# An attention and feed-forward kernel on eight cores: value products moved behind the second dense product of each unit, and two steps of VectorE swapped

### Which function is being tuned?

```python
# x: (32, 2048, 1024) f32; Wq, Wk, Wv, Wo: (1024, 1024); w_gate, w_up: (4096, 1024); w_down: (1024, 4096)
def attn(x, Wq, Wk, Wv, Wo):                      # 16 heads of 64
    q, k, v = proj(Wq), proj(Wk), proj(Wv)
    scores = einsum('bnsd,bntd->bnst', q, k) * scale
    mask = abs(i - j) <= 128, row 0 and column 0 all True
    out = softmax(where(mask, scores, -inf)) @ v
    return out @ Wo.T
def ffn(x, w_gate, w_up, w_down):                 # bitlinear: int8-like activations, ternary weights
    return bitlinear(silu(bitlinear(x, w_gate)) * bitlinear(x, w_up), w_down)
x = x + layernorm(attn(layernorm(x), Wq, Wk, Wv, Wo))
x = x + layernorm(ffn(layernorm(x), w_gate, w_up, w_down))
```

### What was edited?

On TensorE the value products of the unit before are issued behind the unit's `v` or `wo` product and no longer between the `qk` product and it. On VectorE `norm_av` comes behind the copy that empties the `v` product into `Vt`; in units 2 and 3 there is no such copy, and the order there is as before. Instructions, operands and buffers are otherwise the same.

```diff
@@ tensor_a
                 mm.then_inc(sem["fill"], 1)
-            if u > 0 and is_tile(T):
-                values(T, u - 1)
-            if u == 0 and is_tile(T - 1):
-                values(T - 1, 3)
             if u < 2 and is_tile(p):
                 n = fill["v", p, u]
...
                                    start=(hc == 0), stop=(hc == HC - 1))
                 mm.then_inc(sem["fill"], 1)
+            if u > 0 and is_tile(T):
+                values(T, u - 1)
+            if u == 0 and is_tile(T - 1):
+                values(T - 1, 3)
             if u == 3 and p in h.plan.means:
@@ vector_a
             if u == 3 and is_tile(T):
                 mini_sum(T)
-            if u > 0 and is_tile(T):
-                norm_av(T, u - 1)
-            if u == 0 and is_tile(T - 1):
-                norm_av(T - 1, 3)
             if u < 2 and is_tile(p):
                 ps, empty = filled(("v", p, u))
                 o = VW * (p % 8) + VP * 4 * u
                 v.tensor_copy(
                     h.Vt[:, o:o + 4 * VP].rearrange("p (a b) -> p a b", b=VP)[:, :, 2:130],
                     ps.rearrange("p (a b) -> p a b", b=128)).then_inc(empty, 1)
+            if u > 0 and is_tile(T):
+                norm_av(T, u - 1)
+            if u == 0 and is_tile(T - 1):
+                norm_av(T - 1, 3)
```

### What does the profiler show before the change?

The page is one execution under the profiler, slowest core; times in us unless marked ns, Lnnn a source line. Parts: engine busy times, 40 slices in busy tenths (PEclk is TensorE's granted clock), DMA queues, the critical chain, the costliest instruction groups (busy, mean ns, idle before and its releaser), DMA issues.

```text
span 4232.7 us, 82106 instructions; the slowest of 8 cores (4223.3 to 4232.7 us)
## 1 busy us (share of the span) xinstructions
PE 4105.8 (97%) x28322; PEld 2055.4 (49%) x28322; DVE 2441.0 (58%) x5877; ACT 2088.2 (49%) x2782; POOL 282.3 (7%) x198
## 2 busy tenths in 40 slices
PE   5999999999998799999999999999999999999998
PEld 2555555555554344444444444444444444444444
DVE  3666666666655556555555555555555555655554
ACT  2777677677665244444444444444444444444443
POOL 2011211222211000000000000000000000000000
PEclk9999999999998899999999999999999999999999
DMA  9555555555531500000000000000000000000000
GB/s 209 158 152 159 164 163 158 160 157 166 161 100 54 140 16 16 23 16 23 16 16 23 16 23 16 23 16 16 23 16 23 16 20 19 16 23 16 23 11 21
DMA packets 117086, 273.75 MB, mean 65 GB/s; under 512 B 10188, under 2 KB 51148, under 8 KB 116688
## 3 DMA queue, kind: packets, MB, share of 16 engines
q1 hardware_dynamic: 108368, 260.10, 20.2%
q0 software_dynamic: 8320, 8.39, 1.4%
HBM read 213.93 MB, written 62.91 MB: 65 GB/s over the span
## 4 chain that ended last, share of the span: by engine, by line
PE 95%; DVE 2%; issue 1%; ACT 1%; POOL 1%; DMA 0%; DVEq 0%; POOLq 0%; ACTq 0%; SPq 0%
PE PA L868 21%; PE W L309 11%; PE PC L839 10%; PE PE L848 10%; PE PF L848 10%; PE PD L839 10%; PE W L337 6%; PE W L325 5%; PE PB L819 3%; PE S L195 2%; PE AV L224 2%; PE W L233 2%; PE W L272 1%; PE AV L220 1%; PE W L255 0%
## 5 line engine op out<-in xcount | busy, mean ns | idle before, releaser
L868 PE MATMUL PA<-wd_sb,hqT 128*128 128x512 fp8e4 x4096 | 967.4, 379 | 3.0 <-ACT d_sb L1021 1.8
L868 PEld LDWEIGHTS PA<-wd_sb,hqT 128*128 128x128 bf16 x4096 | 379.3, 98 | 366.0 <-issue 3.3
L1042 ACT ACTIVATE hqT<-PB,cm 128x512 bf16<-128x512 f32 x512 | 350.0, 684 | 385.0 <-PE PB L819 385.0
L1030 ACT ACTIVATE gs_sb<-PD,czero,statsC 128x512 bf16<-128x512 f32 x256 | 199.7, 780 | 652.8 <-PE PD L839 648.6
L839 PE MATMUL PC<-wg_sb,xqT 128*128 128x512 fp8e4 x2048 | 485.5, 380 | 2.5 <-ACT xqT L1000 2.5
L1030 ACT ACTIVATE gs_sb<-PC,czero,statsC 128x512 bf16<-128x512 f32 x256 | 199.6, 780 | 581.3 <-PE PC L839 581.3
L848 PE MATMUL PF<-wu_sb,xqT 128*128 128x512 fp8e4 x2048 | 483.8, 379 | 0.5 <-DVE Hb L975 0.5
L848 PE MATMUL PE<-wu_sb,xqT 128*128 128x512 fp8e4 x2048 | 484.1, 379 | 0.0
L839 PE MATMUL PD<-wg_sb,xqT 128*128 128x512 fp8e4 x2048 | 483.8, 379 | 0.0
L975 DVE SCALAR_TENSOR_TENSOR Hb<-gs_sb,statsC,PF 128x512 bf16<-128x512 bf16 x256 | 190.4, 744 | 492.9 <-PE PF L848 492.9
L975 DVE SCALAR_TENSOR_TENSOR Hb<-gs_sb,statsC,PE 128x512 bf16<-128x512 bf16 x256 | 191.2, 747 | 421.8 <-PE PE L848 402.6
(11 more groups left out here) (145 smaller groups left out, 4746.9 us busy)
## 6 DMA issues: line engine op xcount, KB each, us to landing
xt<-x SPq DMA_DIRECT2D x64, 512.0 KB, 6.8
wld<-wg SPq DMA_DIRECT2D x64, 512.0 KB, 4.4
xr<-x SPq DMA_DIRECT2D x64, 512.0 KB, 7.5
wld<-wu SPq DMA_DIRECT2D x64, 512.0 KB, 4.6
wld<-wd SPq DMA_DIRECT2D x64, 512.0 KB, 4.3
y<-out_sb SPq DMA_DIRECT2D x64, 512.0 KB, 2.9
x1t<-x1d SPq DMA_DIRECT2D x64, 256.0 KB, 3.3
x1d<-x1s SPq DMA_DIRECT2D x60, 256.0 KB, 5.0
```

What stands on the lines that cost most here:

```text
L868: mm = t_.matmul(ps["PA"][:, 512 * hf:512 * (hf + 1)], h.hqT[c % 4][:, 128 * j:128 * (j + 1)], h.wd_sb[:, H * ic + 512 * hf:H * ic + 512 * ...
L1030: s_.activation(h.gs_sb[b % 2][:], h.gate_ps[b % 2], AF.Silu, scale=h.statsC[t % 4][:, 17:18], bias=h.czero[:]).then_inc(sem["silu"], 1)
L1042: s_.activation(h.hqT[c % 4][:], ps["PB"][:, 512 * (u % 2):512 * (u % 2) + 512], AF.Identity, bias=h.cm1536[:]).then_inc(sem["flip_e"], 1)
```

### How long did it take before?

| | |
|---|---|
| time, median of 3 | 4233.71 us (4233.26 to 4234.67) |
| profiled execution | 4234.2 us; span of the slowest core 4232.7 us, of the others from 4223.3 us |
| busy over the span | PE 97%, DVE 58%, ACT 49%, POOL 7% |
| chain that ended last | PE 95%, DVE 2%, issue 1%, ACT 1% |
| 500 to 700 us | PE 198.85 us busy of 200, DVE 127.66, ACT 144.45, granted clock 1.00 |
| 1300 to 1400 us | PE 72.31 us busy of 100, granted clock 0.77 |
| pieces of the chain at 613 us | `v` product 1.73 us, scores 0.44 us |

### Faster or slower?

Run time went up by 0.67%.

The changed kernel takes 4263.43 us (median), the kernel before 4234.12 us in the same comparison: a ratio of 1.0067, 95% interval 1.0053 to 1.0081, so 29 us or 0.7% slower.

A forecast was written before the change was run, and what follows sets the result against it. The prediction took TensorE to bound the attention stage: 59 x 0.85 = 50 us of new waits, less 5 us for overlap and catching up, gives +45 us on 4233.7 us. Forecast 4279 us, range 4264 to 4296 us.

The forecast's parts named there:

- TensorE bounds the attention stage: Attention stage, 500 to 700 us: TensorE is busy 198.85 of 200 us at full clock, the chain nearly all PE.
- each added wait there is paid in full: Attention stage: any new wait of TensorE adds its full length, and the change removes no work.
- A wait of 0.8 to 0.9 us per period before the transposition: Unit 1, transposition of AO: TensorE idles 0.8 to 0.9 us in 59 periods, 59 x 0.85 = 50 us.
- 45 (50 less 5): New waits of 50 us, on top of existing ones, less 5 us for overlap and engines catching up elsewhere: +45 us.
- The copy ahead of the normalising holds the reciprocal up "a little": VectorE emptying unit 0's value projection: copy lasts until 0.87 us, while the value products' end is seen at 0.76.
- outside this one place the later value products cost nothing: Elsewhere than unit 1's transposition: a whole unit remains until the next value products need AV, so no cost.
- The strongest way to the other side: Both AO waits, 17.7 and 8.7 us, vanish and the new one hides behind queued work: 4207 us; chance of faster 0.03.

### Why the forecast had the direction right and the size wrong

The main cause of the slower time: in the first unit of each period (unit 0) the value products moved behind a dense product of 1.73 us that used to lie between them and the transposition of AO in unit 1. In a passage at 590 us VectorE's reciprocal starts 0.29 us after the value products have left TensorE, the scaling 0.27 us later, it takes 0.42 us, and the transposition starts 0.27 us behind it: 1.25 us, in which TensorE has only the scores to do (0.44 us). So 0.81 us are lost. With that unit alone put back to the order before, the kernel took 4219.1 instead of 4262.4 us, its wait for AO fell from 56.2 us (62 times) to 14.7 us (14 times), and the period from 21.08 to 20.40 us.

Step by step:

- That TensorE bounds the attention stage, and that each added wait there is paid in full: right. The granted clock is 1.00 from 500 to 700 us both times, and PE's busy time in those 200 us fell from 198.85 to 185.64 us on the slowest core; part of this last difference is missing records of matmuls, so the length of the period carries the argument, 20.33 to 21.08 us.
- A wait of 0.8 to 0.9 us per period before the transposition: right as a wait, 0.81 us in the passage above and 56.2 us in 62 waits over the stage. Mis-sized as a difference: the transposition waited before as well (17.7 us in the list, and in the median period it started 0.62 us after the scores, where 0.44 is possible). Unit 1 grew by 0.59 us at the median and by 34 us from tile 1 to tile 59, where the forecast had 45 (50 less 5). The old wait had to be taken off and not added to.
- The copy ahead of the normalising holds the reciprocal up "a little": right. With TensorE changed and VectorE left in its old order unit 1 took 5.66 us and not 5.73. What the forecast left out is the copy's use: that same kernel took 4291.4 us, 29 us more than the whole change, because the dense product of unit 2 then waits for the bank that the copy empties (30.6 us in 50 waits).
- That outside this one place the later value products cost nothing, because AV is needed only a unit later: this step failed, in both directions. AV was not the only thing that hung on their place; the PSUM banks and the order on the other engines did too.
  - In unit 3 the output projection, now directly behind the other dense product, meets a PSUM bank that VectorE empties only after the mask of the same unit. The value products used to fill most of that time. The list has 18.0 us of waits in 47 periods. With unit 3 alone put back the kernel took 4242.7 us, 20 us less, and the period fell by 0.49 us. Against the kernel before the median unit 3 is only 0.30 us longer, since 0.19 us came back by way of unit 2: its output projection ends sooner, ScalarE takes the next exponentials 0.61 and not 0.81 us after the scores, and the bank is free that much sooner.
  - In unit 2 the bank of the value projection is emptied sooner and the unit is 0.13 us shorter at the median, 7 us from tile 1 to tile 59.
  - In the last five tiles, where no projections of new tiles are left, the output projection now runs while TensorE would wait for AV: that wait fell from 8.3 to 0.2 us on core 2 and the stretch from 67.7 to 55.7 us. With the changed order only there the kernel took 4217.9 us, 16 us below the kernel before.
- The sum: from tile 1 to tile 59, 34 us in unit 1, 13 in unit 3 and 2 in unit 0, less 7 in unit 2, are 42 us. That is near the forecast of 45 by luck: a term too large and terms left out nearly cancel. The end of the stage takes 12 us off on core 2 and 15 on cores 0 and 7, which leaves 27 to 30 us, and 28 to 29 were measured. The forecast came out too slow because it priced the steady periods and never looked at the periods of another make-up at the end.
- The strongest way to the other side, in which both waits for AO vanish (4207 us): it did not happen in the steady periods, though it names what happens at the end. With the changed order in units 1 and 2 only, the kernel took 4206.1 us. The wait before the transposition was still 18.3 us there (17.8 before, core 2), so this is not that rival's mechanism: the period fell from 20.33 to 20.00 us by units 2 and 3. The move does gain where neither the transposition nor that late bank stands behind it.

The gain at the end has two parts in the trace that no run separates. On core 2 the waits of the value products are 8.1 us shorter, and the output projection's matmuls are 410 instead of 445 ns long on average, with PE 3.1 us less busy. Two windows of core 1 before the change show the clock there:

```profile
1322.00:1326.00 4.00, 2.33 (x53) 2.12 (x54) 3.84 (x7) 1.71 (x2) 2.22 (x1) 0.77 0.00 0
1326.00:1330.00 4.00, 4.00 (x22) 1.47 (x19) 1.23 (x3) 0.34 (x1) 0.16 (x1) 0.50 0.62 196
```

The columns are the stretch, its length, the busy time of PE, PEld, DVE, ACT and POOL, the granted clock, DMA share and GB/s. PE is busy 2.33 of 4 us in the first, with a wait of 1.65 us in it and one of 1.01 us shortly before; in the second the clock is 0.50, the lower level of 1.2 GHz, while the output projection takes 3.60 instead of 1.89 us. The Trainium skill, "TensorE: Matmul & The Clock Gate", section "What's actually happening", describes such a gate with two levels that follows how busy TensorE was; the trace agrees, with 1.00 in the dense periods and 0.50 here.

For the bank in unit 3 the Trainium skill, "Perfetto Trace Analysis", section "Optimization Strategy", says that the same gap repeating on the engine that should be saturated can mean too few buffers. The trace agrees in so far as the gap repeats 47 times at 0.4 us at most and hangs on one of three banks; more banks were not tried.

### What carries over to other kernels?

When work is moved behind a long product, list everything the product used to cover: the consumer of the moved result, and each buffer that the work standing in between gave time to come free. Take old waits off a new one at the same place, and price each kind of period by itself, the first and the last ones too: here the same order lost 42 us in the steady part and gained 12 to 15 us in the last five tiles. An order that loses as a whole can gain by parts; with units 1 and 2 alone it was 0.7% faster than the kernel before.

### What did the runs show that I had not expected?

In the last tiles before the change the clock stood at its lower level behind short waits only: the longest one ahead of the stretch at 0.50 was 1.65 us. The product in that stretch took 3.60 instead of 1.89 us, about as much again as that wait. And the order of two steps on VectorE, which is busy 57% of the span, was worth 29 us, 4291.4 against 4262.4 us, through a buffer that is needed in the unit behind.
